# The first layer's block work later, its last tail inside the second layer, and ScalarE's softplus ahead of its Silu bursts

### What is the reference?

```python
def step(h, inp):                       # layer 0, 16 states; x is (8, 256, 128)
    a, bx = inp
    h = a * h + bx
    return (h, h)
...
y = jnp.einsum('lbdn,bln->bld', hs, C_p)
y = y + x_res                           # then a layer norm of y, and
return y @ W_out.T + b_out
...
idx = jnp.argmax(router_probs, axis=-1) # layer 0: one expert for each token
h = jax.nn.relu(jnp.einsum('te,td,edf->tf', onehot, xn, W1) + b1[idx])
...
delta = jax.nn.softplus(delta + dt_proj_b.reshape(N_HEADS, H_DIN))   # layer 1
dA = jnp.exp(d_t[..., None] * A)
s = s * dA + (d_t * u_t)[..., None] * B_t[:, :, None, :]
y_t = jnp.einsum('bhdn,bhn->bhd', s, C_t)
...
h = jax.nn.silu(g) * u                  # layer 1: all 8 experts, F = 512
expert_out = jnp.einsum('ebsf,efh->ebsh', h, w_down)
out = jnp.einsum('ebsh,bse->bsh', expert_out, cw)
...
x = x + s * g                           # in each layer, g = silu(mixture)
```

### What does the change do?

Four parts. First (with the loads of wu for experts 2 to 7 moved from slots 50 to 55 to slots 102 to 107, and the first sums of each later pair of layer 0 up to two slots later), the first layer's 15 blocks start at slot 20 instead of 12, the first four three slots apart, the rest four (the last at slot 73, not 68); the gathers, tanh and gate steps that use them go three to five slots later. Second, layer 0's last tail is issued in slots 0 to 9 of layer 1, and VectorE does two of its copies that ScalarE did; layer 1's first ten up products therefore share one bank instead of the first six, and the first two weighings of tokens read the activations directly rather than their copy XR. Third, FIRST_DVE goes from 5 to 10 (how many first products VectorE forms itself), and layer 1's first head is issued one slot later. Fourth, in the heads of the other pairs of layer 1, the second softplus goes from slot 25 to 23 and the weights' copy (cwT) from 17 to 15, ahead of the Silu bursts at 24 and 16; the logarithm goes from 27 to 26, and the small exponential after it, which brings ScalarE's table back, is left out.

```diff
 DVE0 = {4: "tap1", 5: "tap2", 6: "tap3", 9: "xs", 11: "zx", 17: "rest", 21: "delta"}
 POOL0 = {18: "less"}
-PE10 = {4: "xnT", 7: "logits xi0", 8: "xi1", 9: "z0", 10: "z1", 13: "row0", 14: "row1", 16: "dt0", 17: "dt1", 18: "cwT"}
-ACT10 = {3: "xn", 5: "xnT", 9: "lexp", 11: "xs0 xs1 sz0 sz1", 14: "row0", 15: "row1", 17: "dt0", 18: "dt1", 19: "cwT", 20: "hand",
-         22: "ln", 28: "xr", 29: "dec0"}
-DVE10 = {0: "stat1", 1: "var1", 2: "xn", 8: "lmax", 11: "soft1", 12: "soft2", 13: "soft3", 19: "rest0", 20: "rest1",
-         22: "low", 25: "del0"}
-POOL10 = {1: "var1", 20: "less0", 21: "less1"}
+PE10 = {5: "xnT", 8: "logits xi0", 9: "xi1", 10: "z0", 11: "z1", 14: "row0", 15: "row1", 17: "dt0", 18: "dt1", 19: "cwT"}
+ACT10 = {4: "xn", 6: "xnT", 10: "lexp", 12: "xs0 xs1 sz0 sz1", 15: "row0", 16: "row1", 18: "dt0", 19: "dt1", 20: "cwT", 21: "hand",
+         23: "ln", 29: "dec0"}
+DVE10 = {1: "stat1", 2: "var1", 3: "xn", 9: "lmax", 12: "soft1", 13: "soft2", 14: "soft3", 20: "rest0", 21: "rest1",
+         23: "low", 26: "del0"}
+POOL10 = {2: "var1", 21: "less0", 22: "less1"}
 BANK_OF10 = dict(xnT=7, logits=7, xi0=2, xi1=3, z0=1, z1=7, row0=2, row1=3, dt0=1, dt1=7, cwT=2)
...
 EXTRA = {3: "xi0", 4: "xi1", 5: "z0", 6: "z1"}
-PE1 = {6: "xnT", 8: "logits", 9: "xi0a", 10: "xi0b", 13: "row0 xi1a", 14: "xi1b", 15: "cwT", 17: "dt0", 18: "z0",
-       21: "row1", 22: "z1", 23: "dt1"}
-ACT1 = {5: "xn", 7: "xnT", 10: "lexp", 14: "row0", 17: "cwT", 19: "dt0", 22: "row1", 25: "dt1", 27: "ln", 29: "hand xr",
+PE1 = {6: "xnT", 8: "logits", 9: "xi0a", 10: "xi0b", 13: "row0 xi1a", 15: "cwT xi1b", 17: "dt0", 18: "z0",
+       20: "row1", 22: "dt1 z1"}
+ACT1 = {5: "xn", 7: "xnT", 10: "lexp", 14: "row0", 15: "cwT", 19: "dt0", 21: "row1", 23: "dt1", 26: "ln", 29: "hand xr",
         30: "dec0"}
-DVE1 = {1: "stat1", 2: "var1", 4: "xn", 9: "lmax", 11: "soft1", 12: "soft2", 13: "soft3", 21: "rest0", 26: "rest1",
+DVE1 = {1: "stat1", 2: "var1", 4: "xn", 9: "lmax", 11: "soft1", 12: "soft2", 13: "soft3", 21: "rest0", 24: "rest1",
         29: "del0", 30: "low"}
-POOL1 = {2: "var1", 21: "less0", 27: "less1"}
+POOL1 = {2: "var1", 22: "less0", 25: "less1"}
 XW_SLOT = 30
...
 GROUPS0 = [list(range(N * i + k, N * i + k + GROUP_OF[i])) for i in range(PAIRS) for k in range(0, N, GROUP_OF[i])]
 GROUP0 = {g: n for n, group in enumerate(GROUPS0) for g in group}
-SUM0_AT = [CH0[group[-1]] + (3 if len(group) == 1 else 4) for group in GROUPS0]
+SUM0_AT = [CH0[group[-1]] + (4 if len(group) > 1 else max(3, 5 - group[0] % N) if group[0] >= N else 3) for group in GROUPS0]
 PRODS = 2
...
 POOL_TAIL = {40: "yn2"}
 ACT_TAIL = {43: "yn", 45: "ynT", 47: "s"}
-DVE_TAIL_LAST = {27: "y", 29: "yn1 yn2", 31: "shift"}
-PE_TAIL_LAST = {28: "y"}
-POOL_TAIL_LAST = {29: "yn2"}
-ACT_TAIL_LAST = {}
-ACT_LATE0 = {0: "yn", 1: "ynT", 3: "s"}
-PE_LATE0 = {0: "yn", 2: "s"}
+DVE_TAIL_LAST = PE_TAIL_LAST = POOL_TAIL_LAST = ACT_TAIL_LAST = {}
+FIRST_LATE = 10
+DVE_LATE0 = {0: "y", 3: "yn1 yn2", 5: "shift", 7: "ynT", 9: "s gated"}
+PE_LATE0 = {1: "y", 6: "yn", 8: "s"}
+POOL_LATE0 = {4: "yn2", 9: "out"}
+ACT_LATE0 = {5: "yn"}
 BY_ACT = 2
 SCATTER_AT = [k // 4 for k in range(NT)]
-UP_AT = [12 + 4 * b for b in range(BLOCKS)]
+UP_AT = [20 + 3 * b if b < 4 else 17 + 4 * b for b in range(BLOCKS)]
 TURN_AT, TURN_IN_AT = [at - 2 for at in UP_AT], [at - 1 for at in UP_AT]
...
 SPLIT_AT = [30 + 8 * e for e in range(E)]
 SPLIT_LOW_AT = [at + 4 for at in SPLIT_AT]
-GATHER_AT = [76, 84, 92, 112]
-TANH_AT = [81, 89, 98, 117]
-GATE_AT = [83, 91, 101, 119]
-GATED_AT = [84, 92, 112]
+GATHER_AT = [80, 88, 96, 115]
+TANH_AT = [85, 93, 102, 120]
+GATE_AT = [87, 95, 104, 122]
+GATED_AT = [88, 96, 114]
 AHEAD = 4
-FIRST_DVE = 5
+FIRST_DVE = 10
...
 BANK0 = "xin z dt row".split()
-BANK1 = "xnT logits xi0 row0 xi1 cwT dt0 z0 row1 z1 dt1".split()
+BANK1 = "xnT logits xi0 row0 cwT xi1 dt0 z0 row1 dt1 z1".split()
 BANK10 = list(BANK_OF10)
...
 def up_bank(i, u):
-    return Y_BANK if u % 2 == 0 and (u >= LATE or i > 0 and u < SPARED) else UP_BANK
+    return Y_BANK if u % 2 == 0 and (u >= (LATE if i else FIRST_LATE) or i > 0 and u < SPARED) else UP_BANK
...
                 for e in range(2, E):
-                    if s == UNITS + 16 + e:
+                    if s == 3 * UNITS + 4 + e:
                         load_wu(e)
...
                     if u == LATE + 1 and i + 2 < PAIRS:
                         load_x(i + 2)
-                    if u == LATE:
+                    if u == (LATE if i else FIRST_LATE):
                         send_out(i - 1 if i else PAIRS - 1, int(i > 0))
...
                 if name == "yn2":
                     variance(mv_t, veps_t[:, :], tvar_ready)
+                if name == "ynT":
+                    dve.wait_ge(ynT_ps.sem, ynT_ps.at0(i, 1))
+                    v.tensor_scalar(ynT, tail_bank(i)[:, :], col0("gam"), col0("bet"), ALU.mult, ALU.add).then_inc(ynT_ready.sem, 1)
+                if name == "s":
+                    dve.wait_ge(s_ps.sem, s_ps.at0(i, 1))
+                    v.tensor_copy(so_tile(i), tiles(tail_bank(i)[:, :])).then_inc(s_read.sem, 1)
+                if name == "gated":
+                    gated0(i)
                 if name == "shift":
...
             def late0(i, u):
-                if u == LATE - 1:
-                    gated0(i)
+                for name in now(DVE_LATE0, u):
+                    tail(i, name)
...
             def slot1(i, u, head=None, j=None, late=None):
                 at = in1(i)
-                if late:
+                if late and late is not first_late:
                     late(u)
...
                             form_dx(at, 1, 1, 1, N)
                         form_drive(at, c, c // N, J1)
+                if late is first_late:
+                    late(u)
                 if u == FINISH_Y0:
...
             for s in range(PAIRS * UNITS):
                 slot0(s)
-            for u in range(LATE):
+            for u in range(FIRST_LATE):
                 slot1(0, u, late=first_late)
             for i in range(PAIRS - 1):
-                for u in range(LATE, UNITS):
+                for u in range(LATE if i else FIRST_LATE, UNITS):
                     slot1(i, u, head1, i + 1)
...
             def late0(i, u):
-                if u == LATE - 1:
-                    add_residual(so_tile(i), in0(i))
+                for name in now(POOL_LATE0, u):
+                    if name == "yn2":
+                        root(veps_t[:, :], rstd_t[:, :], tvar_ready.at0(i, 1), tvar_ready, trstd_ready)
+                    if name == "out":
+                        add_residual(so_tile(i), in0(i))
             def weigh_tokens(i, e):
-                if e == 0:
+                if e == 0 and first_pair(i):
+                    pool.wait_ge(*use1(head_read, i, "xnT"))
+                if e == (2 if first_pair(i) else 0):
                     pool.wait_ge(xr_ready.sem, xr_ready.at1(i, 1))
...
                 pool.wait_ge(up_ps.sem, up_ps.at1(i, FT * (e - 1)))
-                p.tensor_tensor(xw[:, e % 2, :], XR[:, :], cwb[:, e % CWR, :], ALU.mult).then_inc(xw_ready.sem, 1)
+                if first_pair(i) and e < 2:
+                    p.tensor_tensor(by_batch(xw[:, e % 2, :]), XNT, by_batch(cwb[:, e % CWR, :]), ALU.mult).then_inc(xw_ready.sem, 1)
+                else:
+                    p.tensor_tensor(xw[:, e % 2, :], XR[:, :], cwb[:, e % CWR, :], ALU.mult).then_inc(xw_ready.sem, 1)
...
             for s in range(PAIRS * UNITS):
                 slot0(s)
-            for u in range(LATE):
+            for u in range(FIRST_LATE):
                 slot1(0, u, late=first_late)
             for i in range(PAIRS - 1):
-                for u in range(LATE, UNITS):
+                for u in range(LATE if i else FIRST_LATE, UNITS):
                     slot1(i, u, head1, i + 1)
...
                     act.wait_ge(xr_ready.sem, xr_ready.at1(j, 0))
                     act.wait_ge(xl_ready.sem, xl_ready.at1(j, 0))
+                    if j == 1:
+                        act.wait_ge(xw_ready.sem, xw_ready.at1(0, 2))
                     a.activation(XNT, by_batch(hb[:, :]), ACT.Copy).then_inc(head_read.sem, 1)
...
                     act.wait_ge(sp_c_ready.sem, sp_c_ready.at1(j, J1))
                     a.activation(sp_l[:, :, :], sp_u[:, :, :], ACT.Ln).then_inc(sp_l_ready.sem, 1)
-                    a.activation(warm[:, :], ones[:, :], ACT.Exp)
+                    if first_pair(j):
+                        a.activation(warm[:, :], ones[:, :], ACT.Exp)
                 if name == "hand":
...
                 for name in now(ACT_LATE0, u):
                     tail(i, name)
+                if u == 2:
+                    head1("xr", 0)
...
                 elif late:
                     late(u)
-                if u == LATE:
+                if u == (LATE if i else FIRST_LATE):
                     keep(i)
...
             for s in range(PAIRS * UNITS):
                 slot0(s)
-            for u in range(LATE):
```

(13 more changed lines are left out.)

### What does the profiler show before the change?

How to read it: one execution, slowest core, us unless ns; L and a number is a source line. 1 busy time by engine, 2 the same in 40 slices (tenths; PEclk the granted TensorE clock), 3 DMA queues, 4 the chain that set the end, 5 groups by cost and what they waited for, 6 DMA issues and landing times. The chain is left out here.

```text
span 718.8 us, 8095 instructions
## 1 busy us (share of the span) xinstructions
PE 592.6 (82%) x1946; PEld 330.9 (46%) x1946; DVE 575.9 (80%) x896; ACT 461.4 (64%) x728; POOL 542.5 (75%) x438
## 2 busy tenths in 40 slices
PE   4544999888556966899979899979899997898996
PEld 3212777665213424454444454435455443544553
DVE  7994669858998774888868988877889677998993
ACT  4732778855733756865787856876765777867550
POOL 2376468945865655799897799898699898798992
PEclk9556999998657966999989999999999999999999
DMA  8166798996776483577765677756676856687760
GB/s 265 60 222 238 274 332 287 332 356 204 240 247 206 132 226 115 147 190 189 184 186 149 172 200 198 189 149 173 150 204 181 201 159 175 171 213 203 204 176 16
DMA packets 71215, 142.24 MB, mean 198 GB/s; under 512 B 8352, under 2 KB 37088, under 8 KB 71168
## 3 DMA queue, kind: packets, MB, share of 16 engines
q1 hardware_dynamic: 67984, 130.74, 64.0%
q0 software_dynamic: 3184, 10.98, 4.5%
HBM read 133.23 MB, written 8.45 MB: 197 GB/s over the span
## 5 line engine op out<-in xcount | busy, mean ns | idle before, releaser
L918 DVE TENSOR_TENSOR_SCAN state<-decay,bank 128x512 f32<-128x512 f32 x128 | 156.0, 1218 | 8.4 <-issue 0.4
L1225 POOL TENSOR_TENSOR product<-state,CB 128x512 f32<-128x512 f32 x90 | 116.5, 1294 | 36.1 <-DVE state L918 32.7
L1948 PE MATMUL bank<-xw,wu 128*128 128x512 f32 x256 | 135.1, 611 | 5.5 <-DVE hid L1026 5.5
L1958 PE MATMUL bank<-hid,wd 128*128 128x512 f32 x256 | 133.9, 605 | 5.2 <-DVE hid L1026 5.2
L1613 ACT ACTIVATE sg<-bank 128x512 f32<-128x512 f32 x128 | 75.5, 598 | 76.4 <-PE bank L1840 65.9
L1227 POOL TENSOR_TENSOR product<-product 128x512 f32<-128x512 f32 x90 | 117.9, 1310 | 7.1
L1026 DVE TENSOR_TENSOR hid<-sg,bank 128x512 f32<-128x512 f32 x128 | 85.2, 668 | 46.9 <-PE bank L1948 45.1
L1852 PE MATMUL bank<-product,early 128*128 128x512 f32 x112 | 72.8, 748 | 40.7 <-POOL product L1270 20.7
L911 DVE TENSOR_TENSOR bank<-bank,CB 128x512 f32<-128x512 f32 x128 | 88.8, 694 | 11.0 <-DMA CB<-crow 9.5
L1838 PE MATMUL bank<-XH,wh 128*128 128x512 f32 x128 | 76.0, 593 | 16.4 <-ACT sg L1613 15.6
L1527 ACT ACTIVATE decay<-delta,negA 128x510 f32<-128x510 f32 x128 | 82.6, 711 | 7.7 <-DVE state L918 5.8
(11 more groups left out here) (227 smaller groups left out, 1093.5 us busy)
## 6 DMA issues: line engine op xcount, KB each, us to landing
CB<-crow SPq DMA_DIRECT2D x256, 256.0 KB, 4.0
CB<-crow SPq DMA_DIRECT2D x44, 512.0 KB
cwb<-cwrow SPq DMA_DIRECT2D x32, 256.0 KB, 4.2
szm<-crow SPq DMA_DIRECT2D x11, 512.0 KB
cwb<-crow SPq DMA_DIRECT2D x9, 512.0 KB
xw<-Wg_dram SPq DMA_DIRECT2D x8, 256.0 KB, 5.7
wu<-Wu_dram SPq DMA_DIRECT2D x8, 256.0 KB
wd<-Wd_dram SPq DMA_DIRECT2D x8, 256.0 KB, 5.0
```

Source lines behind the costliest of these rows:

```text
L918: v.tensor_tensor_scan(state[:, c % RING, :], decay[:, PLACE[c], :], drive, 0.0, ALU.mult, ALU.add).then_inc(state_ready.sem, 1)
L1225: p.tensor_tensor(addend, state[:, c % RING, :], cs, ALU.mult).then_inc(state_used.sem, 1)
L1948: t.matmul(bank[up_bank(i, u)][:, :], wu[:, e, 128 * f:128 * f + 128], xw[:, e % 2, :], start=True, stop=True).then_inc(up_ps.sem, 1)
L1958: ins = t.matmul(bank[OUT_BANK][:, :], wd[:, u, :], hid[:, u % 2, :], start=(u == 0), stop=(u == UNITS - 1))
```

### How fast was the old version?

| what | value |
|---|---|
| median of 3 runs | 726.93 us (722.74 to 727.18) |
| the profiled execution's own time | 720.61 us |
| its span | 718.8 us |
| busy: TensorE, VectorE | 592.6 us (82%), 575.9 us (80%) |
| busy: GpSimd, ScalarE | 542.5 us (75%), 461.4 us (64%) |
| VectorE busy in 50 to 100 us | 30.70 of 50 us |
| VectorE busy in 450 to 500, 500 to 550, 550 to 600 us | 39.70, 44.70, 38.08 of 50 us |

### What happened to the run time?

The edit saved 3.3% of the run time.

| | before | after |
|---|---|---|
| median | 724.84 us (722.54 to 727.18, 4 runs) | 701.49 us (699.85 to 701.78, 4 runs) |
| ratio | | 0.9673, 95% interval 0.9629 to 0.9717 |
| span of the profiled execution | 718.8 us | 700.0 us |
| mean granted TensorE clock, as a share of 2.4 GHz | 0.904 | 0.953 |

The changed kernel is 3.3% faster, about 23 us. The two profiled executions lie closer together, since that of the kernel before (720.61 us) was among its fastest. The page of the changed kernel: the span, busy time by engine, and the span in 40 slices.

The account below looks back on a forecast made before the run. Local stalls between four engines running in program order were taken to set the time. Gains of 7, 3 and 7.5 us, 17.5 us from 726.93 us, gave 709 us; 2 us kept back made 711 us, range 701 to 721.

Parts of the forecast that it names:

- First layer's blocks: First layer: starting blocks eight slots later lets sorted tokens arrive, removing VectorE's 8.8 us stall; 7 us of it gained.
- The seam: Between layers: copy to VectorE and tail between units remove waits of 3.8 and 6.3 us; net of costs, 3 us gained.
- the forecast's strongest case against itself: One bank delays ten up products, late blocks collide with the second pair's head: 735 us; slower by over 1% given 0.05.
- The layer-1 heads: Second layer: softplus, logarithm and table loads no longer stand before a Silu burst; 2.5 us per pair, three times, 7.5 us.

### Why the forecast total just held though its terms did not

The forecast was 711 us (701 to 721); 701.49 us was measured, 0.5 us inside the range: about 23 us gained where 16 us were forecast. The main cause of the outcome is that small steps of ScalarE no longer stand in front of work that TensorE and VectorE wait for, in the heads of layer 1 (norm, router, projections and softplus of the next pair) and at the seam of the layers (the last tail of layer 0; in the traces, from the last scan of layer 0 to the eighth of layer 1). With only the heads' steps moved, and one table load in each left out, the kernel took 711.83 us against 726.02 us (ratio 0.9813, 95% interval 0.9738 to 0.9887); with only the seam changed likewise 711.83 us (0.9832, 0.9773 to 0.989); with only the first layer's blocks later and FIRST_DVE at 10, 726.68 us (1.001, 0.9981 to 1.004). These three together would make 1 - 0.0187 - 0.0168 + 0.001 = 0.9655, and the whole is 0.9673; the intervals leave about 8 us either way, so losses between the parts are not excluded. The forecast's gains of 7, 3 and 7.5 us were right in none of the three sizes; that the time still lies inside the range is luck, since a term that gave nothing was made up for by two that gave more than they were given.

- **First layer's blocks, forecast 7 us: nothing.** This step failed. It took VectorE's stall of 8.8 us as the price, the sorted tokens as back in time, and the work behind as able to keep the lead. VectorE's stall did go, though TensorE still waited 4.1 us for tokens, and by the 16th scan the changed kernel led by 10.7 us. By the 18th it led by 2.5 us: with the first four blocks three slots apart ScalarE waited 12.3 us for down products, up to 3.7 us at a time, and VectorE 9.1 us for a copy standing behind them on ScalarE. These are the lines of the changed kernel, with the idle time before each:

```profile
94.35 0.38 ACT L1579 ACTIVATE hid<-bank 128x256 f32<-128x256 f32 x1 [3.71 <-PE bank L1781]
...
96.06 0.65 ACT L1416 ACTIVATE wh<-xw 128x512 fp32r<-128x512 f32 x1
...
96.74 0.69 DVE L734 TENSOR_TENSOR wl<-xw,wh 128x512 fp32r<-128x512 f32 x1 [9.05 <-ACT wh L1416]
```

  A stall early in a stretch is only worth what the later work does not take back. With all blocks four slots apart ScalarE's waits fell to 4.7 us, but the whole time, 698.42 us, was not clearly better.

- **Most of what was left of the lead was lost at the seam, which no step foresaw.** At the last scan of layer 0 the changed kernel led by 4.6 us. Between that scan and the 8th of layer 1 the kernel with the seam alone needs 31.3 us, the whole change 35.2 us. The 3.9 us match the excess of one instruction. In the whole change:

```profile
255.26 1.27 POOL L1280 TENSOR_TENSOR product<-state,CB 128x512 f32<-128x512 f32 x1
...
256.32 5.63 DVE L1027 TENSOR_TENSOR XL<-XNP,XH 128x512 fp32r<-128x512 f32 x1
...
256.49 1.26 POOL L1202 TENSOR_TENSOR sp_x<-sp_x,sp_e 128x512 f32<-128x512 f32 x1
...
257.71 1.25 POOL L1280 TENSOR_TENSOR product<-state,CB 128x512 f32<-128x512 f32 x1
258.93 1.25 POOL L1202 TENSOR_TENSOR sp_x<-sp_x,sp_e 128x512 f32<-128x512 f32 x1
...
260.15 1.25 POOL L1280 TENSOR_TENSOR product<-state,szm 128x512 f32<-128x512 f32 x1
```

  and with the seam alone, where GpSimd had only one instruction left to run:

```profile
260.55 1.72 POOL L1280 TENSOR_TENSOR product<-state,szm 128x512 f32<-128x512 f32 x1
...
261.07 1.74 DVE L1027 TENSOR_TENSOR XL<-XNP,XH 128x512 fp32r<-128x512 f32 x1
```

  5.63 less 1.74 is 3.9 us. The long form (5.6 to 6.3 us) stands in all three kernels with the late blocks, the short one (1.5 to 1.7 us) in all five without them. In the former the last gather starts 1.4 to 3.3 us before this subtraction, in the latter 10.2 to 11.5 us before it. That the late gathers are what crowds GpSimd's work here is argued from the traces; it was not tried.

- **The seam, forecast 3 us: about 12 us alone.** The mechanism was right (a tail's product waiting for a copy on ScalarE behind decays) and the size wrong. The step named TensorE's wait of 3.8 us and VectorE's of 6.3 us behind it, and counted only 3 us for both; the up products queued behind the tail's products, and those products at the slower clock (3.6 us at a granted clock of 0.50, against 1.8 us at 1.00 once the copy came early), it did not count. Moving only that copy to VectorE made the kernel 6.8 us faster (719.09 against 725.46 us). The rest comes with the rest of the move, which was not divided. The one bank for ten up products, which in the forecast's strongest case against itself brought the time to 735 us, cost little: in 245 to 300 us TensorE waited 1.5 us in all for VectorE's multiplications, against 1.4 us before, and 3.5 us with the seam alone.

- **The layer-1 heads, forecast 7.5 us: 13.6 us alone by the ratio, 9.7 us in the trace.** Mechanism right (softplus, logarithm and table loads in front of a Silu burst that TensorE waits for), size too small. Per pair 2.5 us were counted. The trace gives 3.2 us. What follows the wait has a price too, which probably makes the difference: behind its gap of 4.72 us TensorE worked at 1.2 GHz for 5 us, and in that time VectorE stood idle for 4.47 us. This is that stretch of the kernel before, the granted clock third from the end of the row (0.50 of 2.4 GHz); TensorE was busy throughout, VectorE 1.52 of 5.10 us:

```profile
373.90:379.00 5.10, 5.07 (x9) 3.16 (x10) 1.52 (x2) 3.14 (x5) 4.87 (x5) 0.50 0.94 245
```

  With the order right and the table load kept, the kernel took 713.55 us against 725.46 us (0.985), so the order of the steps carries most of it; what leaving out the loads adds, 0.6 us by the scans and 2.7 us by the ratios, is not settled. A load takes 1.28 us each time: in the kernel before, one starts at 370.49 us and its exponential at 371.78 us. The Trainium skill, page "ScalarE: Activation LUTs", section "What ACT_TABLE_LOAD costs", gives about 1283 ns for the load, and the trace agrees, with 1283 ns in every group; the drain of about 1380 ns that it adds is not seen between these two instructions, so here the measurement decides and a load is 1.28 us of ScalarE's time.

### What carries over to other kernels?

Where engines run long bursts in program order, look for small steps that stand directly in front of a burst on which another engine depends; putting them ahead of the previous burst was worth 10.9 us here by the ratio with every instruction kept, 13.6 us with three table loads less, and one copy moved to another engine 6.8 us. Price such a wait by what is queued behind it, the consumers' idle time and the lower clock after it included, not by the length of the wait. And do not count an early stall as gained until the work that was pushed back has been placed: here a lead of 10.7 us at the 16th scan was 2.5 us at the 18th.

### What did the runs show of the hardware?

A `tensor_tensor` on VectorE with both inputs in SBUF stood for 5.6 to 6.3 us in the three kernels with the late blocks, while GpSimd ran five elementwise instructions without a gap, 1.22 us from start to start; in the later pairs the same instruction took 0.68 to 0.86 us. In the changed kernel its end (261.95 us) lies just behind that of the last of the five (261.40 us): it did not get in between. The Trainium skill, page "SBUF — State Buffer", section "SBUF: two separate sides", says that these two engines take a shared port pair as an exclusive lock for a whole instruction, and that the other one fully blocks. The trace agrees as to blocking; the block measured here lasted over five instructions, not one. But a gapless queue on GpSimd is not enough for it. In the kernel before VectorE got in between two instructions that stood just as close:

```profile
256.81 2.49 POOL L1192 TENSOR_TENSOR sp_x<-sp_x,sp_e 128x512 f32<-128x512 f32 x2
...
258.38 1.47 DVE L1019 TENSOR_TENSOR XL<-XNP,XH 128x512 fp32r<-128x512 f32 x1
...
259.26 1.71 POOL L1270 TENSOR_TENSOR product<-state,CB 128x512 f32<-128x512 f32 x1
```

It ended at 259.85 us, and GpSimd's next instruction was 1.71 us long instead of 1.27 us. What decides between the two cases stays open.

The granted clock of TensorE was 0.73 of 2.4 GHz in 250 to 300 us before and 0.83 after. In that stretch TensorE's waits were up to 3.8 us long before and up to 4.8 us after, so the longest wait alone does not tell the clock.
